# Transposing the first attention two heads at a time in a two-layer graph attention kernel

## The diff under test

`attn` becomes [128, 2, pair, head, 64]: the first half holds the scores of all heads side by side, the second is used only as room for the loaded x. VectorE multiplies by the inverse sum once, at v = 10. TensorE transposes two neighbouring heads (2 x 64 columns) in one transpose: four transposes for both pairs, all at v = 12, into the same bank; partitions 0 to 63 then hold the even heads, 64 to 127 the odd heads. ScalarE rounds the even half at v = 13 and the odd half at v = 14, with two instructions each over 64 partitions x 512 elements, one to partitions 0 to 63 of `attn_t_hi` and one to 64 to 127; VectorE subtracts in the same way, twice two instructions.

```diff
-        attn = sb("attn", [P, CP, NH, 2, N])
+        attn = sb("attn", [P, 2, CP, NH, N])
...
-        attn_g = attn[:, :, :, :, :].rearrange("p a h d n -> p (a h) d n")
-        scores_g, attn_copy = attn_g[:, :, 0, :], attn_g[:, :, 1, :]
+        attn_flat = attn[:, :, :, :, :].rearrange("p d a h n -> p (d a h n)")
+        scores_g = attn[:, 0, :, :, :].rearrange("p a h n -> p (a h) n")
+        two_heads = attn[:, 0, :, :, :].rearrange("p a (g e) n -> p a g (e n)", e=2)
...
+        both_halves = (slice(0, N), slice(N, P))
+        attn_t_of = lambda s, to, e: s[to, :, :, :].rearrange("p a (g e) n -> p e (a g) n", e=2)[:, e, :, :]
+        attn_t_from = lambda e: x_ps[0][both_halves[e], :].rearrange("p (k n) -> p k n", n=P)
...
                 if p == 0:
-                    after(sp, attn_t_ps, c * CP)
+                    after(sp, attn_t_ps, c)
...
-            def transpose_attn(c, p):
-                if p == 0:
-                    pe.wait_ge(attn_done, c + 1)
-                else:
-                    pe.wait_ge(attn_t_lo_done, c * CP + p)
-                for h in range(NH):
-                    twice = attn[:, p, h, :, :].rearrange("p d n -> p (d n)")
-                    last = transpose(x_ps[0][:, h * P:(h + 1) * P], twice, ident[:, :])
+            def transpose_attn(c):
+                pe.wait_ge(attn_done, c + 1)
+                for p in range(CP):
+                    for g in range(NH // 2):
+                        k = p * NH // 2 + g
+                        last = transpose(x_ps[0][:, k * P:(k + 1) * P], two_heads[:, p, g, :], ident[:, :])
                 last.then_inc(attn_t_ps, 1)
...
                 if q == 0:
-                    pe.wait_ge(attn_t_lo_done, c * CP + CP)
+                    pe.wait_ge(attn_t_lo_done, c * 2 + 2)
...
                         if v == 12:
-                            transpose_attn(c + 1, 0)
-                        if v == 14:
-                            transpose_attn(c + 1, 1)
+                            transpose_attn(c + 1)
...
-            def attn_t_round(c, p):
-                act.wait_ge(attn_t_ps, c * CP + p + 1)
+            def attn_t_round(c, e):
+
+                act.wait_ge(attn_t_ps, c + 1)
                 after(act, g_ps, c * GQ)
-                act.activation(attn_t_hi[:, p, :, :].rearrange("p h n -> p (h n)"), x_ps[0][:, :], copy)\
-                    .then_inc(attn_t_hi_done, 1)
+                for to in both_halves:
+                    last = act.activation(attn_t_of(attn_t_hi, to, e), attn_t_from(e), copy)
+                last.then_inc(attn_t_hi_done, 1)
...
-                        if v == 13:
-                            attn_t_round(c + 1, 0)
-                        if v == 15:
-                            attn_t_round(c + 1, 1)
+                        if v in (13, 14):
+                            attn_t_round(c + 1, v - 13)
...
             def normalise(c):
                 sums_of(c)
-                scaled_by(c, True)
-                scaled_by(c, False)
-
-            def attn_t_rest(c, p):
-                dve.wait_ge(attn_t_hi_done, c * CP + p + 1)
-                hi, lo = (s[:, p, :, :].rearrange("p h n -> p (h n)") for s in (attn_t_hi, attn_t_lo))
-                tt(lo, x_ps[0][:, :], hi.bitcast(F32), ALU.subtract).then_inc(attn_t_lo_done, 1)
+                softmaxed(c)
+
+            def attn_t_rest(c, e):
+                dve.wait_ge(attn_t_hi_done, c * 2 + e + 1)
+                for to in both_halves:
+                    last = tt(attn_t_of(attn_t_lo, to, e), attn_t_from(e),
+                              attn_t_of(attn_t_hi, to, e).bitcast(F32), ALU.subtract)
+                last.then_inc(attn_t_lo_done, 1)
...
-                        if v == 9:
-                            scaled_by(c + 1, True)
                         if v == 10:
-                            scaled_by(c + 1, False)
-                        if v == 13:
-                            attn_t_rest(c + 1, 0)
-                        if v == 15:
-                            attn_t_rest(c + 1, 1)
+                            softmaxed(c + 1)
+                        if v in (13, 14):
+                            attn_t_rest(c + 1, v - 13)
```

## What the kernel has to compute

```python
def _gat_heads(x, adj, W, a):
    Wh = jnp.einsum('bnf,hfo->bhno', x, W)
    f1 = jnp.einsum('bhno,ho->bhn', Wh, a[:, :O])
    f2 = jnp.einsum('bhno,ho->bhn', Wh, a[:, O:])
    e = f1[:, :, :, None] + f2[:, :, None, :]
    e = jnp.where(e > 0, e, LEAKY_ALPHA * e)
    e = jnp.where(adj[None, None] > 0, e, NEG_INF)
    attn = jax.nn.softmax(e, axis=-1)
    return jnp.einsum('bhnm,bhmo->bhno', attn, Wh)
h = jax.nn.elu(_gat_heads(enc_inputs, adj, W_heads, a_heads))      # 4 heads, 512 -> 512
h = jnp.transpose(h, (0, 2, 1, 3)).reshape(B, N, -1)
out = _gat_heads(h, adj, W_out[None], a_out[None])[:, 0]           # 1 head, 2048 -> 512
out = jax.nn.elu(out)
ffn = jnp.maximum(out @ w1 + b1, 0.0) @ w2 + b2
y = ffn + out                                                      # then two layer norms
```

## The kernel as it stood

| | |
|---|---|
| median of 3 runs | 2199.12 us (2198.6 to 2199.14) |
| the profiled execution, its own time | 2199.19 us |
| its span, first to last instruction | 2197.4 us |
| TensorE busy | 2121.6 us (97%) |
| VectorE busy | 1595.2 us (73%) |
| ScalarE busy | 909.7 us (41%) |
| GpSimd busy | 970.8 us (44%) |
| chunk 0's first gather matmul starts | 67.97 us |
| last gather matmuls start | 1740.5 us |

### Profiler output for the unedited kernel

How to read it: one execution, slowest core, us unless ns; L and a number is a source line. 1 busy time by engine, 2 the same in 40 slices (tenths; PEclk the granted TensorE clock), 3 DMA queues, 4 the chain that set the end, 5 groups by cost and what they waited for, 6 DMA issues and landing times.

```text
span 2197.4 us, 43176 instructions
## 1 busy us (share of the span) xinstructions
PE 2121.6 (97%) x13952; PEld 1932.6 (88%) x13952; DVE 1595.2 (73%) x3228; ACT 909.7 (41%) x2122; POOL 970.8 (44%) x1019
## 2 busy tenths in 40 slices
PE   0799999999999999999999999999999999999997
PEld 0799999999999999999999999999999988999996
DVE  6776666666666666676667676666666669999998
ACT  2444444444444444444444444444444444444443
POOL 5443333333333333333333333333333337777776
PEclk9999999999999999999999999999999999999999
DMA  4301111111111111111111111111111133334342
GB/s 139 120 30 39 44 38 38 38 38 39 42 45 41 42 38 38 38 38 38 38 38 38 38 38 38 38 38 38 38 41 41 39 106 120 139 118 140 120 141 87
DMA packets 72279, 131.89 MB, mean 60 GB/s; under 512 B 8752, under 2 KB 8752, under 8 KB 72240
## 3 DMA queue, kind: packets, MB, share of 16 engines
q1 hardware_dynamic: 72240, 131.40, 17.8%
HBM read 97.81 MB, written 33.55 MB: 60 GB/s over the span
## 4 chain that ended last, share of the span: by engine, by line
PE 94%; DVE 2%; issue 2%; POOL 1%; DMA 0%; ACT 0%; POOLq 0%; SPq 0%; DVEq 0%; ACTq 0%
PE h_ps L403 11%; PE h_ps L405 11%; PE h_ps L404 11%; PE t_ps L419 11%; PE t_ps L418 11%; PE t_ps L417 11%; PE x_ps L350 3%; PE h_ps L499 2%; PE h_ps L501 2%; PE h_ps L500 2%; PE t_ps L515 2%; PE t_ps L514 2%; PE t_ps L513 2%; PE h_ps L387 1%; PE h_ps L388 1%
## 5 line engine op out<-in xcount | busy, mean ns | idle before, releaser
L1048 POOL TENSOR_TENSOR h_lo<-h_full,h_hi 128x256 fp32r<-128x256 f32 x512 | 397.7, 777 | 1062.0 <-ACT h_hi L644 1052.6
L403 PE MATMUL h_ps<-g_hi,wh_hi 128*128 128x256 f32 x2048 | 589.9, 288 | 0.7 <-DVE g_lo L791 0.4
L405 PE MATMUL h_ps<-g_hi,wh_lo 128*128 128x256 f32 x2048 | 578.6, 283 | 0.0
L404 PE MATMUL h_ps<-g_lo,wh_hi 128*128 128x256 f32 x2048 | 577.4, 282 | 0.0
L863 DVE TENSOR_SCALAR h_full<-h_full 128x256 f32<-128x256 f32 x512 | 279.2, 545 | 408.8 <-ACT h_full L615 408.6
L419 PE MATMUL t_ps<-wo_hi,h_lo 128*128 128x512 f32 x1024 | 403.8, 394 | 0.0
L418 PE MATMUL t_ps<-wo_lo,h_hi 128*128 128x512 f32 x1024 | 402.8, 393 | 0.0
L417 PE MATMUL t_ps<-wo_hi,h_hi 128*128 128x512 f32 x1024 | 401.9, 392 | 0.0
L403 PEld LDWEIGHTS h_ps<-g_hi,wh_hi 128*128 128x128 f32 x2048 | 386.5, 189 | 13.9 <-DVE g_lo L791 0.6
L404 PEld LDWEIGHTS h_ps<-g_lo,wh_hi 128*128 128x128 f32 x2048 | 385.8, 188 | 12.2
L405 PEld LDWEIGHTS h_ps<-g_hi,wh_lo 128*128 128x128 f32 x2048 | 385.9, 188 | 0.0
(11 more groups left out here) (117 smaller groups left out, 3832.1 us busy)
## 6 DMA issues: line engine op xcount, KB each, us to landing
x_dup<-in_x SPq DMA_DIRECT2D x256, 128.0 KB, 2.6
attn<-in_x_t SPq DMA_DIRECT2D x64, 256.0 KB, 2.8
mid<-o_buf SPq DMA_DIRECT2D x64, 256.0 KB, 2.1
o_in<-mid SPq DMA_DIRECT2D x32, 512.0 KB, 3.7
x_again<-in_x SPq DMA_DIRECT2D x32, 512.0 KB, 4.3
out<-res SPq DMA_DIRECT2D x64, 256.0 KB, 2.1
wh_raw<-in_w_heads SPq DMA_DIRECT2D x4, 1024.0 KB, 11.8
wo_raw<-in_w_out SPq DMA_DIRECT2D x2, 2048.0 KB, 12.1
```

The source lines that it names most:

```text
L403: mm(to, w_hi, g_hi[:, h, ft, :], start=ft == 0, stop=False)
L404: mm(to, w_hi, g_lo[:, h, ft, :], start=False, stop=False)
L405: last = mm(to, w_lo, g_hi[:, h, ft, :], start=False, stop=ft == FT - 1)
L1048: tt(h_lo[:, v % RING, :], h_full[:, v % 2, :], h_hi[:, v % RING, :].bitcast(F32), ALU.subtract).then_inc(h_lo_done, 1)
```

## Expected

TensorE, which waits for nobody in the steady chunks, was taken as the bound. Removed transposes (13.6 us) plus a shorter front (0.7) sum to 14.3 us, so 2184.8 us against the median 2199.12; range 2182.5 to 2188.5.

## On the chip

Change in run time: -0.57%.

The changed kernel takes 2186.61 us, median of five runs (2185.82 to 2186.72), against 2199.12 us before: a ratio of 0.9943, 95% interval 0.9928 to 0.9957. That is 12.5 us less; 14.3 were forecast, and the time lies inside the range of 2182.5 to 2188.5. The profiled execution is the shortest of the five, with 2185.82 us for a span of 2184.0.

The account below looks back on a forecast made before the run.

Parts of the forecast that it names:

- The bound and the mechanism: Steady chunks: TensorE waits for nobody, so an instruction taken from it is worth its whole step; forecast case's chance 0.86.
- The price of the group: TensorE's four transposes at v = 14: 0.44 us a chunk, 31 times, 13.6 us in all.
- a period that shrinks by another amount than 0.44: Sign of being wrong: the step between two v = 12 groups shortens by something other than 0.44 us.
- a late neighbour: TensorE, the matmul behind a group of transposes: late by 0.08 us, counted in the group's 0.44.
- VectorE and ScalarE in the chunks: Tiles 13 to 15: narrow copies of 0.59 us and subtractions of 0.68 us are covered and cost nothing.
- tile 15's elu: VectorE, before the next gather: ends near 1034.9 us; TensorE asks for it in step 1, 0.48 us after 1036.03.
- The rival in which slow writes make it slower: VectorE writing the other half is slow; at 2.0 us a subtraction, 2.6 us wait a chunk, 2265 us; chance 0.03.
- the start of the waits: Gather step 1: TensorE starts to wait for tile 15's elu once a subtraction takes 1.35 us; gain gone at 1.5.
- The front: Serial chain before chunk 0: 7.06 us becomes 6.23, 0.8 less, of which 0.7 us was taken as gain.
- the overlap: Front: successive instructions overlap, so VectorE's subtractions step by 0.61 us and ScalarE's first rounding by 0.49.
- this case: Overlap lost at changes of half: 0.3 us more at v = 14, covered, and 0.2 us more in the front.
- a wait of 0.1 us a chunk: Part of rival B, tile 14 or 15 late in some chunks; widened the upper end to 2188.5; B's chance 0.07.

Follow-up runs that it names:

- the doubled pairs: Changed kernel with VectorE doing each of its two pairs of subtractions twice in every chunk, not in the front: 2203.93 us.
- a second set: The changed kernel measured once more, with nothing changed: 2186.29 us.
- the four 64 x 64 blocks of the second attention: Changed kernel with one transpose of attn2 for both pairs, ScalarE and VectorE each writing four 64 x 64 blocks: 2183.52 us, ratio to before 0.9929.
- the run with the odd pair repeated: Changed kernel with only VectorE's odd pair of subtractions, at v = 14, done twice in every chunk: 2191.22 us.

## Review

### Why the prediction was right, and where it was off

*The bound and the mechanism* were right: TensorE waits nowhere in the steady chunks, before and after, and a chunk became shorter by a group of transposes. The group given back at another place returns all but 0.01 us of it.

*The price of the group*, the step of 0.78 - 0.34 = 0.44 us, was the term of the sum that was mis-sized. The period shrank by 0.407, so 31 groups gave 12.6 us and not 13.6; a period that shrinks by another amount than 0.44 was named as a sign of being wrong, and on this size it was. The 0.44 us is right for the stretch over which I read it; but the twenty-two matmuls behind it get 0.03 us longer when the group goes. It lies below the 0.43 to 0.45 that I had given as its bounds, because those took in the rounding of the two starts and not what happens behind them. My explanation of the 0.44 as 0.35 for the transposes and 0.08 for a late neighbour was also not how it works: it is four times 0.11.

*VectorE and ScalarE in the chunks* cost nothing, as forecast, and the durations taken were right: 0.69 against 0.68, and 0.59 us. Their pairs are 0.1 us longer than I took, for want of overlap. The multiplication was worth nothing. The forecast placed tile 15's elu 1.6 us ahead of its reader; it is 1.44 ahead, 1.3 by the reader's weight load. The rival in which slow writes make it slower was placed at the right point. I had put the start of the waits at a duration of 1.35 us and the end of the gain at 1.5: at 1.4 us (the doubled pairs) the wait is 0.54 a chunk and the gain is gone, so by the forecast's own formula both points lie some 0.1 us lower.

*The front* was to give 0.7 us and gives 0.41 (7.06 to 6.65). The step that failed is the overlap: 4 x 0.61 for VectorE and 0.49 for ScalarE's first step, where the instructions change halves and take 0.70 and 0.60. The forecast had named this case and priced it at 0.2 us, but its sum went by the rows of full-width instructions. At 0.08 us for each of three changes VectorE's part is 0.24 us longer, and with ScalarE's 0.1 the front's gain is close to what it is.

*The sum* by these measured terms is 12.6 + 0.4 = 13.0 us, or 2186.1. The five runs of after lie at 2185.82 and then at 2186.53 to 2186.72, and a second set has a median of 2186.29. What is left, up to 0.5 us, no run here assigns; one kernel's times differ by that much and more.

*The range* was partly luck. The sizes of the forecast alone gave 2182.9 to 2186.1, and 2186.61 lies above that. It is inside the stated range because the upper end was moved to 2188.5 for a wait of 0.1 us a chunk, and there is no such wait. The gain fell short of 14.3 us by 1.0 for the groups, 0.3 for the front and the 0.5 left open, all on the same side.

### What to carry to other kernels

Where the engine that bounds a loop never waits, an instruction taken from it is worth its step, and nothing else is: here 0.407 of 53.860 us a chunk, while more than 1 us of VectorE's time beside it was worth nothing. Take the price from the period of the loop, two marks far apart, or from a stretch that reaches well past the instruction, and not from its neighbours. Here an instruction that covers half the partitions took as long as one that covers all (0.69 against 0.68 us), so a trade of one transpose for two narrow copies pays only while the copies are covered; find that cover from the reader's weight load, and not from its matmul.

### What the runs showed of the hardware that was not expected

- VectorE and ScalarE overlap two instructions by 0.08 to 0.1 us when both keep their partitions (128 x 512: 1.29 us for two of 0.68; 64 x 256: 0.75 for two of 0.42). When the half of the partitions that they write changes, they don't overlap (64 x 512 on VectorE: 1.38 to 1.40 for two of 0.69). Where only the half of PSUM that they read changes, between neighbours in the four 64 x 64 blocks of the second attention, none is seen either (0.92 us for four of 0.22), but no run has that size with the halves kept.
- A matmul whose wait ends at about its time is itself 0.04 us late and makes the next one 0.14 us late, and no table of waits lists it (0.149 us a chunk in the run with the odd pair repeated). It is seen in the timeline of the weight loads, where the load starts 0.16 us behind the matmul in front of it instead of with it.
- The matmul behind a transpose starts 0.02 to 0.03 us after it, and the one behind that 0.20 later instead of 0.12. The 0.11 us of a transpose are there in full even when it stands alone.
- After the long waits of the front, TensorE's steps are 0.21 us for 11 to 25 matmuls, and then 0.12, while the granted clock is given as 1.00. Two profiles of one kernel differ by 1 or 2 steps, kernels with the same front by up to 14; what sets the number is open.
- VectorE and ScalarE can work on the two 64-partition halves of one PSUM bank in turn, one subtracting while the other rounds; it shortened the front's stretch from 6.65 to 6.09 us.
